# Second-half scans as one 512-wide scan with a carried first column, with other routes, slots and end-stage functions, in a decoder layer on eight cores

**Profile.** The page is one execution under the profiler, slowest core; times in us unless marked ns, Lnnn a source line. Parts: engine busy times, 40 slices in busy tenths (PEclk is TensorE's granted clock), DMA queues, the critical chain, the costliest instruction groups (busy, mean ns, idle before and its releaser), DMA issues. The chain is left out here.

```text
span 780.8 us, 13216 instructions; the slowest of 8 cores (771.4 to 780.8 us)
## 1 busy us (share of the span) xinstructions
PE 700.8 (90%) x4218; PEld 580.1 (74%) x4218; DVE 658.1 (84%) x996; ACT 608.1 (78%) x1294; POOL 634.5 (81%) x323
## 2 busy tenths in 40 slices
PE   1847998989989999999899898998989987999998
PEld 1736887878878788788788787887877876875665
DVE  2147999999998999989999999999899999564832
ACT  4269899988899999999989999899988888233320
POOL 6179989999999999999999999999999999310000
PEclk9967999999999999999999999999999999996999
DMA  8040230410501305004032041230310400010000
GB/s 189 6 138 1 44 89 1 119 19 2 132 1 45 94 2 118 15 1 138 2 88 44 1 124 15 8 113 1 99 26 2 118 1 1 1 34 1 0 1 27
DMA packets 73607, 36.31 MB, mean 47 GB/s; under 512 B 58882, under 2 KB 66818, under 8 KB 73540
## 3 DMA queue, kind: packets, MB, share of 16 engines
q1 hardware_dynamic: 71666, 35.43, 19.2%
q10 hardware_dynamic: 1874, 0.05, 0.1%
HBM read 34.35 MB, written 0.92 MB: 45 GB/s over the span
## 5 line engine op out<-in xcount | busy, mean ns | idle before, releaser
L808 POOL TENSOR_TENSOR hb<-dx,b_all 128x1024 f32<-128x1024 f32 x192 | 449.1, 2370 | 8.8 <-DMA b_all<-b_dram 4.0
L468 ACT ACTIVATE da<-delta,neg_a 128x256 f32<-128x256 f32 (+1 forms) x768 | 330.2, 469 | 30.9 <-DVE hb L869 16.3
L869 DVE TENSOR_TENSOR_SCAN hb<-da,hb 128x512 f32<-128x512 f32 x192 | 223.4, 1205 | 13.8 <-POOL hb L808 13.8
L638 PE MATMUL ht<-ident,hb 128*128 128x128 f32 x1392 | 205.7, 278 | 21.4 <-DVE hb L869 16.9
L638 PEld LDWEIGHTS ht<-ident,hb 128*128 128x128 f32 x1392 | 166.4, 143 | 54.0 <-DVE hb L869 19.6
L873 DVE TENSOR_TENSOR_SCAN hb<-da,state,hb 128x256 f32<-128x256 f32 x192 | 140.0, 729 | 7.0 <-issue 3.7
L874 DVE TENSOR_TENSOR_SCAN hb<-da,state,hb 128x256 f32<-128x256 f32 x192 | 138.6, 722 | 0.0
L581 PE MATMUL fr<-sq,w_in 128*128 128x256 f32 x384 | 94.8, 392 | 13.4 <-DVE sq L851 10.8
L818 POOL TENSOR_TENSOR acc_p<-acc_p,scaled 128x1024 f32<-128x1024 f32 x42 | 99.6, 2371 | 1.6 <-ACT scaled L493 1.6
L581 PEld LDWEIGHTS fr<-sq,w_in 128*128 128x128 f32 x384 | 71.9, 196 | 24.8 <-DVE sq L851 12.8
L596 PE MATMUL fr<-xs,conv_diag 128*128 128x256 f32 x384 | 90.1, 379 | 0.0
(11 more groups left out here) (170 smaller groups left out, 841.8 us busy)
## 6 DMA issues: line engine op xcount, KB each, us to landing
b_all<-b_dram SPq DMA_DIRECT2D x48, 512.0 KB, 6.9
c_all<-b_dram SPq DMA_DIRECT2D x18, 128.0 KB, 8.3
state<-hb SPq DMA_DIRECT2D x96, 2.0 KB, 2.0
w_in<-in_L_attn_W_in SPq DMA_DIRECT2D x2, 512.0 KB, 8.6
w_int<-in_L_ffn_w_gate SPq DMA_DIRECT2D x3, 256.0 KB, 8.2
w_int<-in_L_ffn_w_up SPq DMA_DIRECT2D x3, 256.0 KB, 3.1
w_int<-in_L_ffn_w_down SPq DMA_DIRECT2D x3, 256.0 KB, 8.2
hb<-in_x SPq DMA_DIRECT2D x1, 512.0 KB, 5.8
```

The costliest lines, as they stand in the source:

```text
L468: last = act.activation(da[:, at % DA, t0, t:], delta[:, s % 2, c, t:], ACT.Exp, scale=neg_a[:, c, n:n + 1])
L638: last = pe.transpose(ht[:, at % HT, c * P:(c + 1) * P], hb[:, m % HB, c, j * P:(j + 1) * P], ident[:])
L808: pool.tensor_tensor(hb[:, m % HB], dx[:], b_all[:, m // BN % RING, m % BN, :].unsqueeze(1).broadcast_to([P, EC, T]), ALU.mult).then_inc(d ...
L869: dve.tensor_tensor_scan(flat(h), flat(decays), flat(h), 0.0, ALU.mult, ALU.add).then_inc(scanned, 1)
```

**Timings so far.**

| what | value |
|---|---|
| time of the kernel before, median of 2 runs | 795.11 us (785.73 and 804.48) |
| the profiled execution's own time | 782.6 us |
| its span on the slowest core | 780.8 us |
| busy: PE, PEld, DVE, ACT, POOL | 700.8, 580.1, 658.1, 608.1, 634.5 us |
| 357 to 410 us (about one stage): PE, DVE, ACT, POOL busy of 53.0 us | 49.56, 51.89, 48.35, 52.58 us |
| 0 to 40 us: PE, DVE, ACT, POOL busy | 21.46, 7.27, 13.86, 14.92 us |
| 690 to 781 us: PE, DVE, ACT, POOL busy of 91 us | 85.25, 45.16, 23.36, 0.00 us |
| cores, shortest and longest span | 771.4 and 780.8 us |

**Computes.**

```python
x = x + mamba_stack(layernorm(x))      # depth = 6, ED = 512 channels, N = 16 states
for _ in range(depth):
    u = rmsnorm(x, rms_w)
    xs, z = split(u @ W_in)
    xc = silu(conv4(xs) + conv_b)
    dt, B, C = split(xc @ W_x)
    delta = softplus(dt @ W_dt + b_dt)
    dA  = exp(delta * A)               # A = -exp(A_log), for each channel and state
    dBx = delta * B * xc
    h[t] = dA[t] * h[t-1] + dBx[t]     # scan over 512 tokens, for each channel and state
    y = sum_n h[..n] * C[..n] + Dp * xc
    x = 2 * x + (y * silu(z)) @ W_out
x = x + mlstm(layernorm(x), ctx)       # 4 heads; log_sigmoid(f) summed over time gives the decay
x = x + (silu(n @ wg.T) * (n @ wu.T)) @ wd.T, n = layernorm(x)
```

**Change tried.** The second halves also scan a pair as one 512-wide scan. The decay of the second block's first token is held at 0 in PSUM throughout, and a new step, carry_in, adds decay\*state to the first column of blocks 1 and 3 of the next state with two one-column tensor_scalar operations; ScalarE computes these first decays in two small activations a second half (kind "first"). The routes get separate tables for the first and for the last stage (route). The slots of the fronts and joins move. The first B load is split so that its first state arrives alone; in the head, two groups of small ScalarE operations move behind the first norm. In the attention the log-sigmoid becomes one Softplus, and in the feed-forward part Silu takes the place of Tanh and one VectorE operation.

```diff
-                ON_POOL = ((0, 3, 8), (0, 1, 2, 7, 8, 9))
-                ON_PE = ((1, 2, 9, 13, 15), (3, 5, 6, 13, 14))
-                ON_C = ((6, 7), (10,))
-                kept = sb(s2, "kept", [P, max(len(ON_PE[k] + ON_C[k]) for k in range(HALVES)), JB, ED])
+                ON_POOL = ((0, 2, 4), (0, 1, 2, 6, 9), (2,), (0, 2, 3, 4, 5, 11, 12))
+                ON_PE = ((1, 6, 9, 13, 15), (3, 5, 8, 13, 14), (5, 7, 9, 14), (6, 7, 10, 13))
+                ON_C = ((3, 8), (7, 10), (8,), ())
+                kept = sb(s2, "kept", [P, max(len(ON_PE[k] + ON_C[k]) for k in range(len(ON_PE))), JB, ED])
                 C_RING = max(len(on) for on in ON_C) + 1
                 c_all = sb(s2, "c_all", [P, C_RING, T])
                 state = sb(s2, "state", [P, EC, N])
+                first_decay = sb(s2, "first_decay", [P, PAIRS, N])
 
...
+                def route(s):
+
+                    if s in (0, STAGES - 1):
+                        return HALVES + s % HALVES
+                    return s % HALVES
+
...
-                DVE_AT = {("yg", 0): 38, ("yg", 1): 38, ("res", 0): 41, ("u", 0): -20, ("xc", 0): -11, ("xc", 1): -11,
+                DVE_AT = {("yg", 0): 38, ("yg", 1): 39, ("res", 0): 41, ("u", 0): -21, ("xc", 0): -13, ("xc", 1): -11,
                           ("g", 0): -7, ("g", 1): -7}
-                ACT_AT = {("floats", 0): 4, ("sq", 0): -23, ("rms", 0): -22, ("xs", 0): -18, ("xs", 1): -16,
-                          ("weights", 0): 11, ("th", 0): -14, ("th", 1): -12, ("dbc", 0): -9, ("tz", 0): -8, ("tz", 1): -7,
-                          ("softplus", 0): -6, ("ct", 0): -6}
-                PE_AT = {("pool", 0, 0): 34, ("pool", 1, 0): 29, ("keep", 0, 3): 31, ("weigh", 0, 2): 32,
-                         ("keep", 0, 4): 35, ("keep", 0, 5): 28, ("y", 0, 0): 37, ("keep", 1, 3): 31, ("weigh", 1, 2): 32,
-                         ("keep", 1, 4): 37, ("keep", 1, 5): 33, ("y", 1, 0): 37, ("o", 0, 0): 38, ("o", 0, 1): 39,
-                         ("o", 1, 0): 39, ("o", 1, 1): 39, ("weights", 0, 0): 11, ("ms", 0, 0): -22, ("rs", 0, 0): -21,
-                         ("xs", 0, 0): -19, ("xs", 0, 1): -19, ("xs", 1, 0): -18, ("xs", 1, 1): -17, ("cv", 0, 0): -16,
-                         ("cv", 0, 1): -16, ("cv", 1, 0): -14, ("cv", 1, 1): -13, ("bc", 0, 0): -12, ("z", 0, 0): -10,
-                         ("bc", 0, 1): -11, ("z", 0, 1): -10, ("z", 1, 0): -8, ("z", 1, 1): -8, ("dl", 0, 0): -6,
-                         ("busy", 0, 0): -7, ("dl", 1, 0): -6, ("busy", 1, 0): -7, ("ct", 0, 0): -6, ("skip", 0, 0): 27,
-                         ("weigh", 0, 0): 32, ("weigh", 0, 1): 31, ("skip", 1, 0): 28, ("weigh", 1, 0): 31,
-                         ("weigh", 1, 1): 34, ("keep", 0, 0): 28, ("keep", 1, 0): 35, ("keep", 0, 1): 27,
-                         ("keep", 1, 1): 30, ("keep", 0, 2): 33, ("keep", 1, 2): 28}
-                POOL_AT = {("dx", 0): -4, ("dx", 1): -4}
+                ACT_AT = {("floats", 0): 4, ("sq", 0): -23, ("rms", 0): -22, ("xs", 0): -20, ("xs", 1): -16,
+                          ("weights", 0): 10, ("th", 0): -15, ("th", 1): -12, ("dbc", 0): -10, ("tz", 0): -8, ("tz", 1): -7,
+                          ("softplus", 0): -6, ("first", 0): -6, ("ct", 0): -5}
+                PE_AT = {("pool", 0, 0): 34, ("pool", 1, 0): 32, ("keep", 0, 3): 34, ("weigh", 0, 2): 33,
+                         ("keep", 0, 4): 35, ("keep", 0, 5): 30, ("y", 0, 0): 36, ("keep", 1, 3): 32, ("weigh", 1, 2): 29,
+                         ("keep", 1, 4): 38, ("keep", 1, 5): 31, ("y", 1, 0): 38, ("o", 0, 0): 39, ("o", 0, 1): 39,
+                         ("o", 1, 0): 40, ("o", 1, 1): 40, ("weights", 0, 0): 10, ("ms", 0, 0): -23, ("rs", 0, 0): -22,
+                         ("xs", 0, 0): -20, ("xs", 0, 1): -20, ("xs", 1, 0): -20, ("xs", 1, 1): -19, ("cv", 0, 0): -18,
+                         ("cv", 0, 1): -15, ("cv", 1, 0): -14, ("cv", 1, 1): -14, ("bc", 0, 0): -12, ("z", 0, 0): -11,
+                         ("bc", 0, 1): -10, ("z", 0, 1): -10, ("z", 1, 0): -9, ("z", 1, 1): -8, ("dl", 0, 0): -7,
+                         ("busy", 0, 0): -6, ("dl", 1, 0): -6, ("busy", 1, 0): -8, ("ct", 0, 0): -5, ("skip", 0, 0): 27,
+                         ("weigh", 0, 0): 35, ("weigh", 0, 1): 30, ("skip", 1, 0): 28, ("weigh", 1, 0): 31,
+                         ("weigh", 1, 1): 33, ("keep", 0, 0): 27, ("keep", 1, 0): 37, ("keep", 0, 1): 27,
+                         ("keep", 1, 1): 32, ("keep", 0, 2): 34, ("keep", 1, 2): 29}
+                POOL_AT = {("dx", 0): -5, ("dx", 1): -4}
                 A_LAG, P_LAG, DECAY_FIRST = 2, 3, False
-                C_LAG, C_TURN = 2, 1
+                C_LAG, C_TURN = 3, 0
...
                                 at = B_GROUPS * s + k
                                 if at >= RING:
                                     sp.wait_ge(dbx_done, BN * (at - RING + 1))
-                                states = slice(k * BN, (k + 1) * BN)
-                                sp.dma_start(b_all[:, at % RING], b_dram[states].partition_broadcast(P)).then_inc(b_spread[k], 16)
-                            for k, n in enumerate(ON_C[s % HALVES]):
+                                begin = 1 if at == 0 else 0
+                                if begin:
+                                    sp.dma_start(b_all[:, 0, 0:1], b_dram[0:1].partition_broadcast(P)).then_inc(b_first, 16)
...
+                            elif kind == "first":
+                                if s % HALVES == 0:
+                                    return
+                                act.wait_ge(a_set, 1)
+                                act.wait_ge(delta_done, PAIRS * (s + 1))
+                                if s >= HALVES:
+                                    act.wait_ge(carried, N * (s // HALVES))
+                                for i in range(PAIRS):
+                                    last = act.activation(first_decay[:, i, :], neg_a[:, 2 * i + 1, :], ACT.Exp,
+                                                          scale=delta[:, par, 2 * i + 1, 0:1])
+                                last.then_inc(first_done, 1)
...
                             s, n = m // N, m % N
-                            later = s % HALVES
                             if n == 0:
                                 act.wait_ge(a_set, 1)
                                 act.wait_ge(delta_done, PAIRS * s + p + 1)
                             at = PAIRS * m + p
                             if at >= DA:
                                 act.wait_ge(scanned, at - DA + 1)
-                            if not later and s and at - SLOTS * s < DA:
-                                act.activation(da[:, at % DA, 1, 0:1], neg_a[:, 0, 0:1], ACT.Copy, scale=0.0)
                             for t0 in range(2):
-                                c, t = 2 * p + t0, 0 if later else t0
-                                last = act.activation(da[:, at % DA, t0, t:], delta[:, s % 2, c, t:], ACT.Exp,
+                                c = 2 * p + t0
+                                last = act.activation(da[:, at % DA, t0, t0:], delta[:, s % 2, c, t0:], ACT.Exp,
                                                       scale=neg_a[:, c, n:n + 1])
                             last.then_inc(da_done, 1)
...
+                        def rows_of_bias():
+
+                            bias_piece(2)
+                            act.wait_ge(const_set, 7)
+                            for n, row in enumerate(PART_ROWS):
+                                act.wait_ge(part_done, n + 1)
+                                act.activation(bias_parts[row:row + 1], bias_part[:, n], ACT.Copy).then_inc(parts_set, 1)
+
+                        def decay_rates():
+
+                            act.wait_ge(a_in, 16)
+                            act.activation(neg_a[:], neg_a[:], ACT.Exp).then_inc(a_exp, 1)
 
...
-                        act.wait_ge(a_in, 16)
-                        act.activation(neg_a[:], neg_a[:], ACT.Exp).then_inc(a_exp, 1)
                         for k in range(DC):
                             act.wait_ge(ln_tr, k + 1)
                             act.activation(xT[:, k, :], fr[:, k].rearrange("p a t -> p (a t)"), ACT.Copy).then_inc(xT_done, 1)
-                        bias_piece(2)
-                        act.wait_ge(const_set, 7)
-                        for n, row in enumerate(PART_ROWS):
-                            act.wait_ge(part_done, n + 1)
-                            act.activation(bias_parts[row:row + 1], bias_part[:, n], ACT.Copy).then_inc(parts_set, 1)
                         act.wait_ge(consts, 2)
                         act.wait_ge(xT_done, DC)
                         for w in range(-1, STAGES + 1):
...
+                                    if kind == "rms" and s == 0:
+                                        decay_rates()
+                                        rows_of_bias()
...
-                                        stay_busy(m, p, (0, 2)[i])
```

(103 more changed lines are left out.)

**After the run.** Change in run time: +1.9%.

The changed kernel takes 797.93 us (median of 11 runs, 796.53 to 799.06). Against the kernel before, run beside it, the ratio is 1.0193 (95% interval 1.0172 to 1.0215): 15 us slower, where 774 us was forecast, from 763 to 789. The interval reaches across 2%, so whether the kernel is slower by over 2% is not settled; that it is slower is.

A forecast was written before the change was run, and what follows sets the result against it. GpSimd was taken to bound the kernel between 100 and 670 us; gains in the head, first stage, last stage and log-sigmoid sum to 10 us of 782.6, so 773 us, stated as 774 us with execution spread, from 763 to 789.

The forecast's parts named there:

- the price of the column step: Second halves, VectorE: the column step was priced like the small tensor_scalar, 0.137 us.
- the price of what was removed: Second halves, VectorE: a pair of 256-wide scans costs 1.46 us at most, a 512-wide one 1.16 us.
- That is off the path: Ten middle stages: VectorE's gain, about 5 us a second half at best, leaves their length unchanged within a microsecond each.
- The way to the other side: Second halves: exposed carried columns stall VectorE 0.3 us a state, 96 states, 29 us less 10, 802 us; over 2% slower: 0.07.
- A time over 2% slower: Whole kernel: outcome slower by over 2%, chance 0.07, beside 0.60 for within 2% and 0.33 for faster by over 2%.
- The first dx, which ends the head: Head: small ScalarE operations leave its chain, about 2 us shorter.
- The first stage: First stage: three GpSimd operations fewer but four more VectorE routes of 1.45 us, about 1 us; B's first state, about 2 us.
- B's first state: Before the first product: it arrives alone, so most of the 3.95 us wait goes, about 2 us.
- The last stage: Last stage: two adds move behind GpSimd's last product, 2 x 2.3 us, of which VectorE lets through about 3.
- Attention and feed-forward: Tail: 2 us from the log-sigmoid; nothing from Silu, as the feed-forward chain is TensorE's.
- The log-sigmoid's chain: Attention: it loses two ScalarE steps of 0.63 us and the subtraction of 0.68 us, 2 us.

**Why the prediction was wrong.**

The prediction was that GpSimd bounds the stages from start to end and has equally many operations in the ten middle ones, that VectorE would gain up to 5 us in each second half, out of sight, and that the head, the first and the last stage and the tail would give 10 us, for 774 us. The changed kernel took 797.9 us, and the ratio is 1.0193.

**Main cause.** The column step is two one-column operations that VectorE does for each state, beside one 512-wide scan a pair in place of two 256-wide ones. In a second half this new form costs VectorE more than the old one, and VectorE, which had 2 us of slack in a stage of 53.96, then passes GpSimd. Where nothing stands between two states, the changed kernel's VectorE needs 2.94 us from scan to scan, the kernel before 2.56; second halves grew from 54.2 to 56.8 us on average and the ten middle stages from 517.1 to 533.6. Putting the new form alone into the kernel before took it from about 783 to 800.7 us; leaving the column step alone out of the changed kernel (blocks 1 and 3 then start from 0) took it from 797.9 to 777.1 us. Each is one execution, and each moves the time by more than the 15 us lost; with the split scans alone put back in the changed kernel, 10 to 12 us came back, for the reason given under the second cost below.

**The step that failed first: the price of the column step.** It was taken as 0.137 us an operation, after a 4-column tensor_scalar in the tail with an immediate operand. The one here reads two per-partition scalars and takes 0.257 us in the mean; the two of a state delay what follows by 0.35 us when an add or another scan stands there, and by 0.57 us when the scan that waits for them comes next, which was the case for 8 of 16 states in a middle stage. Which part of the 0.257 us comes from the per-partition scalars is not shown; the width can't be it, as the operation of 0.137 us was the wider one. Issued between the two scans of a state, the step cost 0.35 us everywhere, and the kernel took 789.5 to 794.8 us. The Trainium skill, page "VectorE: DVE Perf Modes", section "The TRN2 errata — SBUF-src ops pay a fixed extra latency per instruction", says that VectorE's operations on SBUF data pay a fixed cost for each instruction, so that many small ones pay it each time. The trace agrees in that a single column took 0.257 us, where one tensor_scalar of 512 columns in the same kernel, read from PSUM, took 0.734.

**The step that failed second: the price of what was removed.** Two 256-wide scans were put at 1.46 us at most, by the group's busy time over its count, and for their overlap the sum took off nothing. They start 0.64 us apart, so a pair takes 1.28 us of VectorE. The 512-wide scan from the state is 1.19 us from start to start, not the 1.16 that was taken. The gain is thus 0.09 us a pair, 0.19 us a state, and any column step above 0.19 us loses; the cheapest one seen is 0.35. For 8 states at 0.35 and 8 at 0.57 that is 8 x 0.16 + 8 x 0.38 = 4.3 us more for VectorE in a second half, by estimate; its busy time rose by 3.8 us. About 5 us of gain at best had been forecast.

**"That is off the path" held only for a gain.** This was the step by which the middle stages were to keep their length within a microsecond each. GpSimd's 53.63 us a second half didn't change, as forecast, and with the column step left out second halves average 54.3 us. But an engine with 2 us of slack in 54 is on the path as soon as it gets 3 us dearer. VectorE's busy time in such a stage went from 51.95 to 55.77 us, the stage from 53.96 to 56.96. The way to the other side that the prediction named, a column step exposed by 0.3 us a state beyond what the wider scans save, and 802 us, was this very mechanism, at 0.38 us a state where a scan comes next. That its time lies near the measured one is partly luck: it charged all 96 states in full and left out that VectorE had 2 us of slack in a stage. A time over 2% slower had been given a chance of 0.07.

**The gains around it.** The first dx, which ends the head, came 3.6 us earlier (40.1 to 36.5), where 2 were forecast. The first stage took 2.9 us less, where 3 were forecast, 2 of them for B's first state and 1 for the routes; GpSimd's wait for B ahead of the first product was 0.9 to 4.3 us over the cores before and is none to 2.9 us after. The last stage was forecast 3 us shorter and came out 3.2 longer, as it is a second half too; with the split scans back it took 64.9 instead of 66.9 us, so two thirds of the forecast are there. Attention and feed-forward gave 1.0 us of 2.0, by medians of cores that differ by 4.6 us among themselves before. The log-sigmoid's chain, from the gates' first matmul to the end of the scan for the maximum, did get 2.0 us shorter (694.44 to 702.51 us before, 711.18 to 717.23 after). But TensorE's own work in front of the next operation, the spread of that maximum, took its place. In the chain of waits after (start, us, what), this stretch runs on TensorE alone:

```profile
711.18 1.91 PE ps L1228 x4
713.09 2.35 PE ps L1242 x8
715.44 2.65 PE ps L1204 x22
718.09 0.98 PE ps L1268 x8
719.07 1.82 PE ps L1235 x4
```

VectorE's scan for the maximum after, and the first and last line of the same stretch in the chain before:

```profile
716.02 1.21 DVE L1382 TENSOR_TENSOR_SCAN gm<-ga 4x512 f32<-4x512 f32 x1
...
694.44 1.92 PE ps L1186 x4
...
702.56 1.98 PE ps L1193 x4
```

From the gates' first matmul to the first spread of the maximum it takes 719.07 - 711.18 = 7.9 us, where 702.56 - 694.44 = 8.1 were taken before.

**A second cost, hidden by the first.** With the second-half scans alone put back the kernel took 779.9 to 788 us, where about 770 had been expected. Some of its cores waited for the saves, the small DMA copies of each state's last column without which GpSimd may not write the buffer again: GpSimd idled 14.5 us in four waits on one of them, with the saves' landing at a median of 9.8 us where the loads of B and C stood ahead of them. With the loads of C issued behind the saves it took 774.9 to 777.0 us. With the middle stages' routes put back as well it took 784 us, with waits for saves of up to 6.9 us and for scaled products of up to 6.1 us, so the share of the routes in this is open, and so is that of the slots. In the changed kernel as it is these waits are there too, but show no cost of their own: four cores waited 6.1 to 9.0 us for saves and four 1.2 to 2.6, and the ten middle stages took 533.0 to 533.9 us on the first four and 532.4 to 536.4 on the others. A core that waits less for saves waits more for what VectorE delivers late.

**What to carry to other kernels.**

Price a new small instruction by a row of its own form and count the delay to the instruction that waits for it, not its duration. Price a removed one by the distance between starts, as neighbours overlap and a group's busy time over its count hides this when two groups alternate. Merging two scans into one of twice the width saved 0.09 us a pair here, so a fix-up instruction beside the merged one must cost less than that. When one engine has 2 us of slack in a stage of 54, reckon what the stage takes if each estimate on it is off by its own size.

**What the runs showed that was not expected.**

- A 512-wide scan whose initial value comes from SBUF takes 1.271 us, one that starts from a constant 1.207 us, in the same kernel and with 192 of each.
- Two one-column operations delay an independent successor by 0.35 us and the scan that waits for their semaphore by 0.57 us.
- A 2 KB save lands in 2.0 us in the median of a run, but in 9.8 us behind 2 MB of loads of B and 256 KB of C in the same queue, and in 4.1 us in another execution of the same kernel on the same core number. In that execution the two cores on which GpSimd waited for saves were the longest, 786 us beside 763.5 to 772.3.
